# Scaling product rows on ScalarE and adding them 512 wide on VectorE, in the first pass of a four-layer graph kernel

### What is the reference?

```python
h = relu(layernorm(x))
x = x + (A / rowsum(A)) @ h @ W_in + (A.T / rowsum(A.T)) @ h @ W_out   # layer 0
h = relu(layernorm(x))
x = x + (A.T @ h) / colsum(A)[:, None]                                 # layer 1
h = relu(layernorm(x))
x = x + concat([h, A @ h], 1) @ W2                                     # layer 2
h = relu(layernorm(x))
x = x + swish(A @ swish(A @ h @ W + b) @ W + b)                        # layer 3
```

### Which lines change?

Before, VectorE took the product rows from PSUM in four instructions of 128 columns, each a multiply by the factor and an add to `x`. After, ScalarE multiplies the four groups in place in PSUM, and VectorE adds 512 columns in one instruction, one quarter later than it did. On ScalarE the scaling stands at the end of the quarter, behind the copies out of `psT` and the turned `hi`, and in the last slab ahead of the norm. The later passes had this form already (`scale_rows` and `plain_add`).

```diff
@@ ScalarE, slab, in the loop over q
+                    if not first and q in (4, 5):
+                        i = q - 4
+                        if i == 0:
+                            act.wait_ge(cs_inv_ok, J)
+                        scale_rows(i, 2 * (J - 1) + i, lambda t: cs_inv[:, i * GT + t:i * GT + t + 1])
+                    if last and u == 0 and q // 4 >= 2:
+                        G = q // 4 - 2
+                        act.wait_ge(rs_inv_ok, G + 1)
+                        scale_rows(G % 2, 2 * (SL - 1) + G, lambda t: rs_inv[:, G * GT + t:G * GT + t + 1])
...
+            def scale_rows(bank, e, inv):
+                act.wait_ge(e_done, e + 1)
+                for t in range(GT):
+                    row = psE[:, bank, t * P:(t + 1) * P]
+                    ins = act.activation(row, row, ACT.Copy, scale=inv(t))
+                ins.then_inc(e_scaled, 1)
...
@@ VectorE
-            def scaled_add(e, bank, first_col, inv):
-                dve.wait_ge(e_done, e + 1)
-                xr = x_rows(first_col)
-                for t in range(GT):
-                    ins = dve.scalar_tensor_tensor(xr(t), psE[:, bank, t * P:(t + 1) * P], inv(t), xr(t),
-                                                   op0=ALU.mult, op1=ALU.add)
-                ins.then_inc(e_used, 1)
-            def plain_add(m, bank, first_col):
-                dve.wait_ge(e_scaled, m + 1)
+            def plain_add(e, bank, first_col):
+                dve.wait_ge(e_scaled, e + 1)
                 xr = x[:, first_col:first_col + BANK]
                 dve.tensor_tensor(xr, psE[:, bank, :], xr, ALU.add).then_inc(e_used, 1)
...
-                        if q in (4, 5):
-                            i = q - 4
-                            if i == 0:
-                                dve.wait_ge(cs_inv_ok, J)
-                            scaled_add(2 * (J - 1) + i, i, J * WIDE - WIDE + i * BANK,
-                                       lambda t, i=i: cs_inv[:, i * GT + t:i * GT + t + 1])
+                        if q in (5, 6):
+                            i = q - 5
+                            plain_add(2 * (J - 1) + i, i, J * WIDE - WIDE + i * BANK)
...
-                        if u == 0 and I >= 2:
+                        if u == 1 and I >= 2:
                             row_update(I - 2)
...
             def row_update(G):
-                dve.wait_ge(rs_inv_ok, G + 1)
-                scaled_add(2 * (SL - 1) + G, G % 2, G * BANK,
-                           lambda t: rs_inv[:, G * GT + t:G * GT + t + 1])
+                plain_add(2 * (SL - 1) + G, G % 2, G * BANK)
```

More of the change, by code:

```diff
@@ L681, in copy_product @@
                     act.activation(pt[:, b * BANK:(b + 1) * BANK], src[:, b, :], ACT.Copy).then_inc(p_out, 1)
-            def scale_rows(bank, e, inv):
-                act.wait_ge(e_done, e + 1)
-                for t in range(GT):
-                    row = psE[:, bank, t * P:(t + 1) * P]
-                    ins = act.activation(row, row, ACT.Copy, scale=inv(t))
-                ins.then_inc(e_scaled, 1)
             def lead_scales(k):
@@ L1094, in last_of_pass0 @@
                     if k == AFTER0["update"][i]:
-                        G = NG - 2 + i
-                        plain_add(i, G % 2, G * BANK)
+                        row_update(NG - 2 + i)
                     col = N - WIDE + i * BANK
@@ L1101, in last_of_pass0 @@
                             dve.wait_ge(e_used, 2 * (SL - 1) + NG)
-                        plain_add(2 + i, i, col)
+                        plain_add(2 * SL + NG - 2 + i, i, col)
                     if k == AFTER0["stats"][i]:
@@ L1121, in last_chunk @@
                     if k == plan["add"][i]:
-                        plain_add(4 + 2 * (c - 1) + i, i, col)
+                        plain_add(E0 + 2 * (c - 1) + i, i, col)
                     if k == plan["stats"][i]:
```

### What did one profiled run look like?

One profiled execution on the slowest core, in us unless ns is written; L12 is line 12 of the kernel. 1 busy time (PEld: TensorE's weight loads), 2 busy tenths in 40 slices (PEclk: granted clock), 3 DMA queues, 4 the chain that ended last, 5 costly groups with the idle time before them and its releaser, 6 DMA issues.

```text
span 1231.1 us, 16400 instructions
## 1 busy us (share of the span) xinstructions
PE 1224.3 (99%) x6148; PEld 1027.9 (83%) x6148; DVE 976.0 (79%) x1288; ACT 897.6 (73%) x1515; POOL 85.2 (7%) x76
## 2 busy tenths in 40 slices
PE   9999999999999999999999999999999999999998
PEld 8888888888888888888888888888888888888887
DVE  8998877877777888998999987756548955549888
ACT  7777777777777898988888976655538844458775
POOL 1100000000000222021101100100001000000000
PEclk9999999999999999999999999999999999999999
DMA  8987778778878988999999999776657975768895
GB/s 311 320 305 274 274 292 288 276 288 295 298 276 306 340 305 318 341 362 331 365 344 360 363 336 340 250 253 211 210 203 256 348 251 205 277 237 306 293 387 175
DMA packets 116703, 362.17 MB, mean 294 GB/s; under 512 B 5776, under 2 KB 12688, under 8 KB 116624
## 3 DMA queue, kind: packets, MB, share of 16 engines
q1 hardware_dynamic: 114512, 360.08, 80.6%
q10 hardware_dynamic: 2112, 1.05, 0.3%
HBM read 291.90 MB, written 69.21 MB: 293 GB/s over the span
## 4 chain that ended last, share of the span: by engine, by line
PE 98%; DVE 1%; POOL 0%; issue 0%; ACT 0%; DVEq 0%; POOLq 0%
PE psP L1310 22%; PE psT L1310 14%; PE psP L1312 11%; PE psT L1359 9%; PE psT L1312 7%; PE psQ L1310 7%; PE psQ L1284 5%; PE psQ L1286 5%; PE psQ L1285 5%; PE psQ L1312 3%; PE psE L1321 2%; PE psP L1286 1%; PE psP L1284 1%; PE psP L1285 1%; PE psE L1405 1%; PE psE L1565 1%
## 5 line engine op out<-in xcount | busy, mean ns | idle before, releaser
L1184 DVE TENSOR_TENSOR lo<-raw,hi 128x1024 fp32r<-128x1024 f32 x231 | 276.2, 1220 | 101.0 <-ACT hi L787 100.2
L787 ACT ACTIVATE hi<-raw 128x1024 fp32r<-128x1024 f32 x231 | 241.2, 1058 | 131.2 <-PE psP L1312 72.5
L1022 DVE TENSOR_TENSOR lo<-stage,hi 128x1024 fp32r<-128x1024 f32 x128 | 156.3, 1221 | 56.9 <-ACT hi L660 55.9
L652 ACT ACTIVATE stage<-psT 128x512 f32<-128x512 f32 x256 | 148.7, 587 | 5.0 <-PE psT L1359 5.0
L660 ACT ACTIVATE hi<-stage 128x1024 fp32r<-128x1024 f32 x71 | 75.2, 1059 | 89.6 <-PE psQ L1286 89.3
L1310 PE MATMUL psP<-hi,h_hi 128*128 128x512 f32 x408 | 134.4, 410 | 0.1
L1359 PE MATMUL psT<-ident,raw 128*128 128x128 f32 x1024 | 133.7, 273 | 0.3 <-ACT stage L652 0.3
L1359 PEld LDWEIGHTS psT<-ident,raw 128*128 128x128 f32 x1024 | 118.6, 140 | 17.1 <-ACT stage L652 2.0
L1046 DVE TENSOR_TENSOR lo<-raw,hi 128x1024 fp32r<-128x1024 f32 x104 | 124.2, 1219 | 9.5 <-ACT hi L753 8.6
L1310 PE MATMUL psP<-lo,h_hi 128*128 128x512 f32 x408 | 126.5, 391 | 0.0
L1312 PE MATMUL psP<-hi,h_lo 128*128 128x512 f32 x408 | 125.9, 390 | 0.0
(11 more groups left out here) (231 smaller groups left out, 2254.5 us busy)
## 6 DMA issues: line engine op xcount, KB each, us to landing
raw<-adjT_scratch SPq DMA_DIRECT2D x144, 1024.0 KB, 5.2
raw<-in_adj_dram SPq DMA_DIRECT2D x122, 1024.0 KB, 7.4
adjT_scratch<-stage SPq DMA_DIRECT2D x64, 1024.0 KB, 5.7
keep<-in_adj_dram SPq DMA_DIRECT2D x4, 1024.0 KB, 11.5
keep<-adjT_scratch SPq DMA_DIRECT2D x3, 1024.0 KB, 5.0
raw<-in_adj_dram SPq DMA_DIRECT2D x4, 512.0 KB, 6.1
acc<-adjT_scratch SPq DMA_DIRECT2D x1, 1024.0 KB, 7.2
out_dram<-x ACTq DMA_DIRECT2D x4, 256.0 KB, 6.4
```

The costliest lines, as they stand in the source:

```text
L652: act.activation(t_dst(q)[:, b, :], psT[:, b, :], ACT.Copy, accum_out=cs_part[:, bass.ds(J, 1), (2 * u + b) * SUP + q // 4:(2 * u + b) * S ...
L787: act.activation(hi_at(place2(n)), tile2(n), ACT.Copy).then_inc(a_hi, 1)
L1022: dve.tensor_tensor(lo_t, t_dst(q), f32(hi_t), ALU.subtract).then_inc(t_lo, 1)
L1184: dve.tensor_tensor(lo_at(place2(n)), tile2(n), f32(hi_at(place2(n))), ALU.subtract).then_inc(a_lo, 1)
```

### How long did it take before?

| | before |
|---|---|
| time, median of 3 (us) | 1232.52 (1232.37 to 1233.08) |
| profiled execution (us) | 1232.97 |
| span of the profile (us) | 1231.1 |
| TensorE busy (PE) | 1224.3 us, 99% |
| VectorE busy (DVE) | 976.0 us, 79% |
| ScalarE busy (ACT) | 897.6 us, 73% |
| granted TensorE clock | 0.999 |
| chain that ended last | PE 98%, DVE 1% |

### What was predicted before the run?

The prediction took TensorE to bound the first pass and summed +1.0 us (second groups' stalls) and +0.5 us (last slab's later groups) to +1.5 us, 0.1%, forecasting 1233.9 us, range 1232.3 to 1236.5.

### What happened to the run time?

The edit hardly moved the run time (+0.15%).

| | before | after |
|---|---|---|
| time, median (us) | 1232.88 | 1234.84 |
| lowest to highest (us) | 1232.37 to 1234.26 | 1234.27 to 1236.30 |
| ratio | | 1.0015 [1.0008, 1.0022] |
| profiled execution (us) | 1232.97 | 1234.27 |

The account below looks back on a forecast made before the run.

Parts of the forecast that it names:

- VectorE's relief gives nothing: First pass: TensorE does not wait for VectorE, so taking four 343 ns multiply-adds a group from it gives nothing back by itself.
- The first group of each slab is absorbed: Slabs 1 to 3, behind quarter 4: the scaling falls into ScalarE's 1.92 us idle time before the turned tile.
- The second group stalls TensorE: Behind the turned tile, scaling delays the copy out of `psT`: stall of some 0.3 us, perhaps 0.5 in last slab, about 1 in all.
- The last slab's later groups add 0.1 us each: Last slab's later quarters: scaling just fills ScalarE's idle time; if each of five groups adds 0.1 us, that is 0.5 us.
- The strongest way to the other side: Last slab: ScalarE's order does not absorb the scaling, TensorE waits about 0.7 us for each of eight groups, giving about 1238 us.

### Why was the prediction right?

**The main cause.** The first pass goes through the matrix in slabs of 32 steps, called quarters. The change gives ScalarE four scalings, 1.00 us, for each of twelve groups of product rows. In one place of each of the slabs 1 to 3, the second group's, behind quarter 5, they stand right ahead of ScalarE's copies out of PSUM, without idle time to take them up. TensorE, which is busy for 99% of the span, may turn (transpose) its next blocks into PSUM only when those copies are done: in slab 1 it begins 0.40 us late and takes 0.20 us longer. Three times 0.5 to 0.6 us is 1.7 us in the trace. The medians differ by 1.96 us (1232.88 and 1234.84, ratio 1.0015); the 0.26 us between the two is within the interval. With only that group of each slab taken back to VectorE the kernel took 1232.86 us against 1232.90 before; with only that group changed it took 1234.94; with all of the change's work, but that group scaled one quarter later, 1233.33.

**VectorE's relief gives nothing.** The prediction said that TensorE does not wait for VectorE, so that taking work from it gains nothing. This held. VectorE lost 3.9 us of busy time, and of the five stretches between fixed instructions of TensorE (its product rows) none became shorter by more than 0.02 us.

**The first group of each slab is absorbed.** That it costs nothing held: with the second group taken back, and this one among the nine groups left on ScalarE, no stretch moved by more than 0.04 us. The place was only partly right. The prediction put it into ScalarE's wait of 1.92 us ahead of a turned (transposed) tile that it splits; in slab 1 that wait only fell to 1.67, and an earlier wait of 0.68 us, for TensorE's turns, took up the larger part.

**The second group stalls TensorE.** The prediction saw it push ScalarE's copy out of PSUM past the time at which TensorE wants the bank. The mechanism was right; the size was forecast as 0.3 us in two slabs and 0.5 in the last, 1.0 in all, and came out as 0.62, 0.52 and 0.58, 1.7 in all, with the last slab no worse than the others. Two readings were off by about the same and cancelled. Four scalings take 1.00 us from the start of the first to the next instruction, where the copy was taken to move by 1.26 (149.74 to 151.0). And TensorE wants the bank 0.25 us sooner than was read: the step was timed from ScalarE's turned tile, while TensorE's turns begin 0.25 us ahead of it (147.48 against 147.73 us). Two things were left out: 0.14 us between the end of the copy and TensorE's start, and the second bank, whose copy starts 0.57 us behind the first, so that the second four turns wait again and the eight take 0.20 us longer. With the 0.26 us from TensorE's wish for the bank to the end of the copy (0.24 by the forecast's figures) these make the 0.60 of slab 1.

**The last slab's later groups add 0.1 us each.** This was wrong, with 0.5 us in the sum: the stretch with six of them took 92.71 us before and after. For five of the six the scaling fell into an idle wait of ScalarE of 1.18 us, which became 0.15 or less, and TensorE's short wait for the copy stayed (0.15 us before, 0.16 after).

**The sum.** Forecast were 1.0 + 0.5 = 1.5 us, which on the first median of 1232.52 gives 1234.0, not quite the 1233.9 that was stated; measured in the trace were 1.7 + 0.0. That the total came near is in part luck: the last slab's term of 0.5, which measured nothing, made up for most of what the stall had too little. The strongest way to the other side, an order of ScalarE in the last slab that would not absorb the scaling, did not come about; of its eight groups one stalls TensorE.

### What carries over to other kernels?

Where one engine hardly ever waits, moving work from a second to a third was worth nothing by itself in this kernel; its price was set by the place in the third engine's order, not by that engine's busy share (73% of ScalarE's span was busy, yet one microsecond in the wrong place cost 0.6). Before giving an engine work, find in the timeline which of its idle waits comes next and whether the limiting engine's release lies before or behind that wait; here one quarter later made the same work free within the interval. Slack that was used up can still be a price: in one execution of the kernel with the later scaling, with 0.15 us of slack left or less, a store that came 0.55 us late was followed by a wait of TensorE of 0.51 us; that the old slack would have hidden it is argued, not shown.

### What did the runs show of the hardware that was not expected?

Four 128 x 128 scalings in PSUM have durations of 319 to 423 ns each, but in the timeline the next ScalarE instruction starts 1.00 us after the first of the four: 0.25 us apiece, since neighbours overlap. The trace of before had this already, in a later pass:

```profile
544.99 1.10 ACT L688 ACTIVATE psE<-psE,c 128x128 f32<-128x128 f32 x4
545.99 1.07 ACT L753 ACTIVATE hi<-raw 128x1024 fp32r<-128x1024 f32 x1
```

The Trainium skill, page "ScalarE: Activation LUTs", section "What ACT_TABLE_LOAD costs", puts an instruction with one pointer operand (there a bias, here the scale) at about 280 ns plus 0.833 ns an element, with an overlap of about 93 ns; an estimate by that is 4 x (387 - 93) = 1.18 us. The trace has 1.00, and the measurement decides.

Behind a scaling, ScalarE's next instructions show longer durations (a 512-column copy 0.61 to 0.64 us instead of 0.57 to 0.60) until its next idle wait, but they start at the same distance (150.35 to 150.92, 0.57 us, as 149.74 to 150.31 before). So the cost of an instruction with work right behind it is read from the distance between starts, not from its duration.

The first product row in slab 1, ahead of any changed instruction, started between 134.4 and 136.1 us in the six traces. A difference of 1 to 2 us between the spans of two single executions says little. The stretches between TensorE's own product rows repeat to 0.04 us over the traces where the same work stalls nothing, and to 0.08 us where one stall is in them; the exception is the one with the late store.
